# Branch order of the two roles, earlier PSUM copies and finer filler in an eight-core transformer layer

## The chip, the cores and the metric

The kernel runs on the 8 cores of one Trainium2 chip. All cores run one program; a test of the core's number sends even cores (0, 2, 4, 6) and odd cores (1, 3, 5, 7) into two different parts of it. The metric is the device time in microseconds (us) of the slowest core. TensorE (PE) does the matmuls, VectorE (DVE) the reductions and copies, ScalarE (ACT) the exponentials and most copies out of PSUM, GpSimd (POOL) and SyncE (SP) issue the DMAs. Cores 0 to 3 are die 0, cores 4 to 7 die 1.

## The reference

One transformer layer over 4 sequences of 2048 tokens with 2048 features and 16 heads:

```python
x = x + attn(layernorm(x))     # causal, 16 heads of 128, biases on Q, K, V and the output
x = x + ffn(layernorm(x))      # down(silu(gate(x)) * up(x)), hidden size 5632
# every ffn weight W = (wq - 128) * scale[row], wq integers 0..255
```

Two cores share a sequence. The even core computes its first 9 tiles of 128 tokens, the odd core its last 7. Because attention is causal, the odd core has to make K and V for all 16 tiles, the even core for 9 only. The even core has more rows in the output projection and the feed-forward part.

## The kernel before

What one core does is described by a `Role`: `ROLES[0]` for even cores, `ROLES[1]` for odd ones. Each engine has its own program (`sp_program`, `pe_program` and so on), in which an `If` on the core's number holds the even role's instructions and the `Else` behind it the odd role's. SP issues the loads of the first two tiles of x, and POOL those of the first weights, ahead of that test.

The stages of a core:

- **Opening.** SP loads x by tiles of 128 tokens. DVE makes the statistics and normalizes, PE transposes (L988), ACT copies the transposes to SBUF (L872), and PE projects V, K and Q of head 0 (L1034). `sp_share` holds back tile 2 of x until the third quarter of the V weights has landed (`wvl[2]`). ACT copies tile 1's transposes only behind its square root for tile 2's statistics, so the second part of the V projection waits for tile 2 of x.
- **Attention**, in slots. A slot k holds the query tiles listed in `qt`: three slots of two to four tiles for each head on even cores, seven slots of one tile on odd cores, where the widths are 2048 down to 1280 columns. In a slot PE computes the scores (L1076, mask L1078) after the previous slot's exponentials have read the same PSUM, DVE takes the row maxima (L617), ACT the exponentials (L893), DVE divides (L626, L629). PE transposes the previous slot's probabilities in up to two parts (L1093) into one PSUM bank, so part 1 must wait until DVE has copied part 0 out (L645). DVE does so in this order: maxima of slot k, copy of part 0 of slot k-1, division in slot k, copy of part 1 of slot k-1.
- **Filler.** Ahead of each of the two parts PE does "filler": projections for the next head (16 matmuls each, `NCH = 16`) and, in the last head, 14 of the 16 matmuls of an output tile (L1051), which DVE adds to x (L653). Filler is cut into halves of a projection and dealt out evenly by `fill_b`; positions are numbered two to a slot. Heads 13 and 14 have little of it, since V is finished by then. ACT copies each finished projection out of PSUM (K L880, Q L883, V L886), always behind the slot's exponentials; the projections use two PSUM banks in turn.
- **Attention output.** `pe_av` (L1110) multiplies the transposed probabilities with V for one group of query tiles. It stands at the end of a slot, and all groups use one PSUM bank, which ACT must have copied out (L901, `av_ev`) before the next group starts. On even cores groups 1 and 2 stand one behind the other at the end of the same slot.
- **Output projection** (L1134), layer norm, the first gate and up blocks (L1166), the further ones by a seven-product scheme (L1194, L1201), the down projection (L1243). After each tile of the latter DVE scales and adds (L780, L783), and SP stores it to y (L448). At the end SP waits for the last stores (L456), leaves the branch, and the program ends (L235).

Of the kernel before, what the change touches and what calls it, by code (L numbers as in the profile page):

```python
# [17 lines left out]
H = 16  # L18
# [11 lines left out]
class Role:  # L30
# [7 lines left out]
    groups: list  # L38
    av_slot: list
    vshare: list  # L40
    fa: list
    hw: int
    dparts: list

    def __post_init__(self):
# [28 lines left out]
        for k in range(self.nslot + 2):  # L74
            for f in self.avs(k):
                self.avn[f] = len(self.avn)
# [37 lines left out]

    def avs(self, k):

        out = []
        for g, s in enumerate(self.av_slot):
            h, r = divmod(k - s, self.ns)
            if r == 0 and 0 <= h < H:  # L120
                out.append((h, g))
        return out

    def fill_b(self):

        out = [[[], []] for _ in range(self.nslot + 2)]
        vs = [("v", b, i) for b in range(1, 4) for i in range(self.nt)]
        for h in range(H):
            if h < H - 1:
                fs = [("k", h + 1, p) for p in range(self.kp)] + [("q", h + 1, p) for p in range(self.qp)]  # L130
                n = self.vshare[h]
                fs, vs = fs + vs[:n], vs[n:]

                npos = 2 * self.ns if n else 2 * self.ns - 1
            else:
                fs = [("o", 0, tt) for tt in range(self.no)]
                npos = 2 * self.ns + 3
            units = [(f, half) for f in fs for half in range(2)]
            for pos in range(npos):
                k = h * self.ns + pos // 2  # L140
                out[k][pos % 2] += units[pos * len(units) // npos:(pos + 1) * len(units) // npos]
        return out

    def mm_at(self, s, name):

        return (s - 2) * len(self.outs) + self.outs.index(name) + 1

    def ends(self, k, pos):

        return [f for f, half in self.fb[k][pos] if half]  # L150


ROLES = [
    Role(first=0, no=9, nt=9, kw=384, qw=384,
         qt=[[8, 6], [7, 5, 1], [4, 3, 2, 0]], groups=[[6, 7, 8], [3, 4, 5], [0, 1, 2]], av_slot=[3, 4, 4],
         vshare=[2, 2, 2, 2, 1, 3, 2, 2, 2, 3, 2, 2, 2, 0, 0],
         fa=[[], [("v", 0, 0), ("v", 0, 1)], [], [("v", 0, 2)], [("v", 0, 3)], [("v", 0, 4)],
             [("v", 0, 5), ("k", 0, 0)], [("v", 0, 6), ("k", 0, 1)],
             [("v", 0, 7), ("q", 0, 0), ("q", 0, 1), ("k", 0, 2), ("q", 0, 2), ("v", 0, 8)]],
         hw=384, dparts=[0, 8, 18, 31, 44]),  # L160
    Role(first=9, no=7, nt=16, kw=512, qw=448,
         qt=[[6], [5], [4], [3], [2], [1], [0]], groups=[[3, 4, 5, 6], [0, 1, 2]], av_slot=[7, 8],
         vshare=[4, 3, 3, 3, 3, 4, 4, 4, 4, 4, 4, 4, 4, 0, 0],
         fa=[[], [("v", 0, 0), ("v", 0, 1)], [], [("v", 0, 2)], [("v", 0, 3)], [("v", 0, 4)],
# [3 lines left out]
         hw=448, dparts=[0, 12, 22, 33, 44]),  # L168
]
# [42 lines left out]
def build_nc():  # L212
# [22 lines left out]
    with ExitStack() as ctx:  # L235
# [667 lines left out]
        def act_share(a, r, m):  # L903
# [87 lines left out]

        def pe_proj_half(t, r, m, f, half):
            kind, h, part = f
            n = r.pj[f]
            if half == 0:
                if n >= 2:
# [14 lines left out]
            pe_proj_chunks(t, r, m, f, 8 * half, 8 * half + 8)  # L1011

# [24 lines left out]

        def pe_o_part_half(t, r, m, tt, half):
            n = r.npj + tt
            if half == 0:  # L1040
                if tt == 0:
# [11 lines left out]
            if half:  # L1053
                mm.then_inc(o_mm, 1)

        def pe_fill(t, r, m, units):
            for f, half in units:
                if f[0] == "o":
                    pe_o_part_half(t, r, m, f[2], half)
                else:  # L1060
                    pe_proj_half(t, r, m, f, half)

# [185 lines left out]
        def pe_share(t, r, m):  # L1248
# [11 lines left out]
            for i in range(2, r.nt):  # L1260
                pe_transpose_tile(t, m, i)
                for f in r.fa[i]:
                    pe_proj_half(t, r, m, f, 0)
                    pe_proj_half(t, r, m, f, 1)
            t.wait_ge(c_msk, 16)
            t.wait_ge(ln_ev, 2 * r.nt)
            for k in range(r.nslot + 2):
                if k < r.nslot:
                    pe_s(t, r, m, k)
                for part in range(2):  # L1270
                    pe_fill(t, r, m, r.fb[k][part])
                    if 1 <= k <= r.nslot and part < len(r.t_parts(k - 1)):
                        pe_tr(t, r, m, k - 1, part)
                for h, g in r.avs(k):
                    pe_av(t, r, m, h, g)
# [28 lines left out]
        def sp_program(s):  # L1304
# [3 lines left out]
            load_x(s, first, 1)  # L1308
            with s.If(s.partition_id() % 2 == 0):
                sp_share(s, ROLES[0], first)  # L1310
            with s.Else():
                sp_share(s, ROLES[1], last)

        def pool_program(g):
            load_wv(g, first, 0)
            with g.If(g.partition_id() % 2 == 0):
                pool_share(g, ROLES[0], first)
            with g.Else():
                pool_share(g, ROLES[1], last)

        def dve_program(v):
            with v.If(v.partition_id() % 2 == 0):
                dve_share(v, ROLES[0], first)
            with v.Else():
                dve_share(v, ROLES[1], last)

        def act_program(a):
            with a.If(a.partition_id() % 2 == 0):
                act_share(a, ROLES[0], first)
            with a.Else():  # L1330
                act_share(a, ROLES[1], last)
# [85 lines left out]
```

## Time and profile before

| | us |
|---|---|
| median of 3 runs (lowest, highest) | 1708.64 (1707.43, 2020.01) |
| time of the profiled execution | 1709.04 |
| its span, core 7, the slowest | 1707.5 |
| spans of the other odd cores | 1700.8 to 1702.9 |
| spans of the even cores | 1697.9 to 1699.3 |
| PE busy on core 7 | 1652.4 (97%) |
| DVE, ACT, POOL busy on core 7 | 994.8, 603.6, 112.7 |

The profiled execution's time is 1.5 us above the span of its slowest core; the span goes from a core's first instruction to its last. PE is the busy engine, so the span of a core is its PE work plus what PE waits for, plus what stands before PE's first and behind its last matmul.

### The profile page before, as it was taken

What the parts mean: (1) busy time and instruction counts of PE and PEld (TensorE: products, weight loads), DVE (VectorE), ACT (ScalarE), POOL (GpSimd) and SP (SyncE); (2) the same over time, 40 slices, a digit from 0 to 9 for tenths busy, and PEclk for the clock granted to TensorE, in tenths of its full rate; (3) what the DMA queues carried; (4) which work ended last, traced back from release to release, by engine and by line L of the source; (5) the groups of instructions that cost most, each with busy time, mean ns of one, the idle gap of its engine ahead of it and who ended that gap; (6) DMA issues with size and microseconds to landing.
All of it is one profiled execution on the core that took longest, in us unless ns stands there. A gap on an engine that the chain in (4) does not pass through costs nothing.

```text
span 1707.5 us, 25940 instructions; the slowest of 8 cores (1697.9 to 1707.5 us)
## 1 busy us (share of the span) xinstructions
PE 1652.4 (97%) x9504; PEld 850.3 (50%) x9504; DVE 994.8 (58%) x1391; ACT 603.6 (35%) x702; POOL 112.7 (7%) x165
## 2 busy tenths in 40 slices
PE   2999999999999999999889999999999999999998
PEld 1554555555555555555444545555555554444444
DVE  4745555555555555556745678888888886133211
ACT  1544343443344433334320435555555553000000
POOL 0000000000000000000042000000011000000000
PEclk8999999999999999999999999999999999999999
DMA  9625111031111401041383665555555565997810
GB/s 230 195 63 98 19 20 26 15 73 26 25 26 26 75 13 26 13 74 26 93 209 77 219 107 99 99 99 99 99 99 99 99 99 87 177 194 173 189 51 32
DMA packets 39347, 152.37 MB, mean 89 GB/s; under 512 B 4912, under 2 KB 4912, under 8 KB 33712
## 3 DMA queue, kind: packets, MB, share of 16 engines
q0 software_dynamic: 22608, 103.29, 35.2%
q1 hardware_dynamic: 16608, 47.33, 8.5%
q8 instruction: 83, 1.36, 0.3%
q14 instruction: 48, 0.39, 0.1%
HBM read 239.21 MB, written 14.68 MB: 149 GB/s over the span
## 4 chain that ended last, share of the span: by engine, by line
PE 92%; DVE 3%; issue 2%; DMA 2%; ACT 1%; DVEq 0%; POOL 0%; ACTq 0%; SPq 0%; POOLq 0%
PE PS L1034 30%; PE PS L1201 26%; PE PS L1243 16%; PE PS L1110 5%; PE PS L1134 4%; PE PS L1076 4%; PE PS L1093 4%; DVE SM L617 2%; PE PS L1166 1%; DMA AR<-wvp 1%; PE PS L988 1%; PE PS L1051 1%; ACT AR L893 1%; DMA AR<-x 0%; PE PS L1078 0%
## 5 line engine op out<-in xcount | busy, mean ns | idle before, releaser
L1034 PE MATMUL PS<-AR 128*128 128x512 bf16 (+1 forms) x2560 | 581.0, 377 | 7.4 <-ACT AR L872 7.4
L1201 PE MATMUL PS<-AR 128*128 128x448 bf16 x2352 | 445.2, 352 | 1.5 <-DVE AR L838 1.2
L1034 PEld LDWEIGHTS PS<-AR 128*128 128x128 bf16 x2560 | 242.9, 99 | 257.5 <-issue 16.1
L1201 PEld LDWEIGHTS PS<-AR 128*128 128x128 bf16 x2352 | 230.0, 98 | 216.7 <-issue 2.3
L893 ACT ACTIVATE AR<-PS,SM 128x2048 bf16<-128x2048 f32 (+6 forms) x112 | 184.5, 1648 | 311.1 <-DVE SM L617 311.1
L1243 PE MATMUL PS<-AR 128*128 128x512 bf16 x1232 | 266.1, 379 | 0.0
L617 DVE TENSOR_REDUCE SM<-PS 128x1 f32<-128x2048 f32 (+6 forms) x112 | 211.7, 1890 | 89.6 <-PE PS L1078 85.8
L645 DVE COPY AR<-PS 128x1024 bf16<-128x1024 bf16 x224 | 132.1, 590 | 161.9 <-PE PS L1093 161.4
L1243 PEld LDWEIGHTS PS<-AR 128*128 128x128 bf16 x1232 | 120.5, 98 | 145.3
L943 ACT ACTIVATE AR<-AR,SM 128x2048 bf16<-128x2048 bf16 x82 | 159.2, 1991 | 0.0
L1093 PEld LDWEIGHTS PS<-IDT,AR 128*128 128x128 bf16 x1456 | 99.7, 98 | 58.3 <-issue 11.0
L1093 PE MATMUL PS<-IDT,AR 128*128 128x128 bf16 x1456 | 118.3, 219 | 7.5 <-DVE AR L645 7.5
L948 ACT ACTIVATE AR<-PS 128x448 f32<-128x448 f32 x84 | 45.7, 544 | 213.2 <-PE PS L1201 212.0
L1076 PE MATMUL PS<-AR 128*128 128x512 bf16 (+3 forms) x400 | 97.0, 360 | 7.0 <-ACT AR L893 5.4
L780 DVE TENSOR_TENSOR PS<-PS,AR 128x512 f32<-128x512 f32 x28 | 19.5, 698 | 142.3 <-PE PS L1243 142.3
L1110 PE MATMUL PS<-AR 128*128 128x512 bf16 (+1 forms) x448 | 84.0, 339 | 0.5 <-issue 0.2
L629 DVE TENSOR_SCALAR AR<-AR,SM 128x2048 bf16<-128x2048 bf16 (+6 forms) x112 | 73.2, 653 | 13.1 <-DVE SM L626 1.4
L1134 PE MATMUL PS<-AR 128*128 128x512 bf16 x350 | 76.4, 379 | 1.1 <-ACT AR L901 1.1
L886 ACT ACTIVATE AR<-PS 128x512 bf16<-128x512 f32 x64 | 38.1, 595 | 81.9 <-PE PS L1034 81.9
L1110 PEld LDWEIGHTS PS<-AR 128*128 128x128 bf16 x448 | 42.4, 98 | 37.1 <-issue 0.9
L626 DVE RECIPROCAL SM<-SM 128x1 f32<-128x1 f32 x112 | 18.0, 160 | 72.5 <-ACT AR L893 72.5
L1134 PEld LDWEIGHTS PS<-AR 128*128 128x128 bf16 x350 | 34.0, 98 | 41.4 <-issue 1.3
(70 smaller groups left out, 1090.9 us busy)
## 6 DMA issues: line engine op xcount, KB each, us to landing
AR<-wgp POOLq DMA_DIRECT2D x44, 512.0 KB, 6.6
AR<-wup POOLq DMA_DIRECT2D x44, 512.0 KB, 6.9
AR<-x SPq DMA_DIRECT2D x16, 1024.0 KB, 6.4
AR<-wdp POOLq DMA_DIRECT2D x8, 1408.0 KB, 33.3
AR<-wvp POOLq DMA_DIRECT2D x16, 512.0 KB, 9.4
AR<-wkp POOLq DMA_DIRECT2D x16, 512.0 KB, 5.1
AR<-wqp POOLq DMA_DIRECT2D x16, 512.0 KB, 5.3
AR<-wop POOLq DMA_DIRECT2D x4, 2048.0 KB, 13.8
```

What stands on the lines that cost most here:

```text
L617: v.reduce_max(neg_max(k, i), psf[:, c0:c0 + r.width(j)], axis=AX.X, negate=True).then_inc(s_mx, 1)
L629: v.tensor_scalar_mul(p, p, row_rcp(k, i)).then_inc(s_sc, 1)
L645: v.tensor_copy(dst, src).then_inc(p_ev, 1)
L893: a.activation(m.pb[k % 2][:, c0:c0 + w], psf[:, c0:c0 + w], AF.Exp, bias=neg_max(k, i), scale=1.0, accum_out=row_sum(k, i)).then_inc(s_ex, 1)
L943: a.activation(w, w, AF.Identity, bias=sm(41)).then_inc(wr_cv[row], 1)
L1034: mm = t.matmul(out, lhs, rhs, start=(c == 0), stop=(c == NCH - 1))
L1076: t.matmul(psf[:, a0:a1], q, m.kb[h % 2][:, a0 - c0:a1 - c0], start=True, stop=a1 < c1)
L1093: mm = t.transpose(bank16(4)[:, col * 128:(col + 1) * 128], m.pb[k % 2][:, c0 + kt * 128:c0 + (kt + 1) * 128], IDT.ap())
L1110: mm = t.matmul(bank(5)[:, q0:gw], m.vt[h // 4 % 2][:, v0:v0 + 128], m.pt[g][:, kt * gw + q0:(kt + 1) * gw], start=(kt == 0), stop=(kt == ...
L1134: mm = t.matmul(bank(o_bank(n)), m.at[:, c0:c0 + 128], m.wo[dm][:, c * 512:(c + 1) * 512], start=(c == c1), stop=(c == NCH - 1))
L1201: mm = t.matmul(ring(j)[:, 0:r.hw], w[:, c * 128:(c + 1) * 128], h[:, c, :], start=(c == 0), stop=(c == 7))
L1243: mm = t.matmul(ring(j), m.a[k][:, tt * 128:(tt + 1) * 128], m.wd[dm % 2][p][:, (k - k0) * 512:(k - k0 + 1) * 512], start=(k == 0), stop=( ...
```

## The change

There are three edits. First, each engine's `If` now holds the odd role and the `Else` the even role. Second, in attention on both roles, ACT does some of the projections' copies earlier: those that end in the first position of a slot within its first 8 matmuls of filler go ahead of the slot's exponentials (`early`), the other ones of the first position behind the first tile's exponential (`middle`; with one tile in a slot, as on odd cores, that is where they stood). On even cores the attention output of group 1 moves from the end of its slot to directly behind the scores (`av_late=[True, False, True]`), and ACT's copy of it ahead of the slot's exponentials. Third, odd cores cut their filler into quarters instead of halves (`cut=4`).

```diff
-    def avs(self, k):
+    def avs(self, k, late):
...
-            if r == 0 and 0 <= h < H:
+            if r == 0 and 0 <= h < H and self.av_late[g] == late:
...
-            units = [(f, half) for f in fs for half in range(2)]
+            units = [(f, piece) for f in fs for piece in range(self.cut)]
...
+    def first_ends(self, k):
+
+        out, n = [], 0
+        for f, piece in self.fb[k][0]:
+            n += NCH // self.cut
+            if piece == self.cut - 1 and n <= 8 and f[0] != "o":
+                out.append(f)
+        return out
...
+         av_late=[True, False, True],
...
-         hw=384, dparts=[0, 8, 18, 31, 44]),
+         hw=384, dparts=[0, 8, 18, 31, 44], cut=2),
...
+         av_late=[True, True],
...
-         hw=448, dparts=[0, 12, 22, 33, 44]),
+         hw=448, dparts=[0, 12, 22, 33, 44], cut=4),
...
-        def act_exp(a, r, m, k):
+        def act_exp(a, r, m, k, between):
...
+                if i == 0:
+                    for f in between:
+                        act_proj(a, r, m, f)
...
             for k in range(r.nslot + 2):
+                for h, g in r.avs(k, False):
+                    act_av(a, r, m, h, g)
+                early = r.first_ends(k)
+                middle = [f for f in r.ends(k, 0) if f[0] != "o" and f not in early]
+                for f in early:
+                    act_proj(a, r, m, f)
                 if k < r.nslot:
-                    act_exp(a, r, m, k)
-                for f in r.ends(k, 0) + r.ends(k, 1):
-                    if f[0] != "o":
-                        act_proj(a, r, m, f)
-                for h, g in r.avs(k):
+                    act_exp(a, r, m, k, middle)
+                for f in ([] if k < r.nslot else middle) + [f for f in r.ends(k, 1) if f[0] != "o"]:
+                    act_proj(a, r, m, f)
+                for h, g in r.avs(k, True):
                     act_av(a, r, m, h, g)
...
-            for c in range(OH // 2 * half, OH // 2 * (half + 1)):
+            for c in range(OH * piece // r.cut, OH * (piece + 1) // r.cut):
...
                 if k < r.nslot:
                     pe_s(t, r, m, k)
+                for h, g in r.avs(k, False):
+                    pe_av(t, r, m, h, g)
...
-            with s.If(s.partition_id() % 2 == 0):
+            with s.If(s.partition_id() % 2 == 1):
+                sp_share(s, ROLES[1], last)
+            with s.Else():
                 sp_share(s, ROLES[0], first)
-            with s.Else():
-                sp_share(s, ROLES[1], last)
...
```

The other four engines' programs get the same exchange. Line numbers move: L1034 becomes L1055, L1076 L1097, L1078 L1099, L1093 L1114, L1110 L1131, L1051 L1072; on ACT L880 becomes L893, L883 L896, and the exponentials L893 become L906.

On PE of an odd core, the first two slots of head 0: scores and mask (L1076, L1078), filler (L1034), transposes (L1093). Before:

```order
L1076 MATMUL PS<-AR 128x512 x4
L1078 MATMUL PS<-MSK,IDT 128x128
L1034 MATMUL PS<-AR 128x512 x16
L1076 MATMUL PS<-AR 128x512 x3
L1076 MATMUL PS<-AR 128x384
L1078 MATMUL PS<-MSK,IDT 128x128
L1034 MATMUL PS<-AR 128x512 x16
L1093 MATMUL PS<-IDT,AR 128x128 x8
L1034 MATMUL PS<-AR 128x512 x8
L1093 MATMUL PS<-IDT,AR 128x128 x8
```

The same place on PE now:

```order
L1097 MATMUL PS<-AR 128x512 x4
L1099 MATMUL PS<-MSK,IDT 128x128
L1055 MATMUL PS<-AR 128x512 x20
L1097 MATMUL PS<-AR 128x512 x3
L1097 MATMUL PS<-AR 128x384
L1099 MATMUL PS<-MSK,IDT 128x128
L1055 MATMUL PS<-AR 128x512 x12
L1114 MATMUL PS<-IDT,AR 128x128 x8
L1055 MATMUL PS<-AR 128x512 x12
L1114 MATMUL PS<-IDT,AR 128x128 x8
```

Slot 0 has 20 matmuls of filler where it had 16; slot 1 keeps 24, as 12 and 12 where it had 16 and 8.

On ACT of an odd core, the last slots of head 14: exponentials of the slots with 1536, 1408 and 1280 columns, and the copies of K (BKS) and Q (BQS). Before:

```order
L893 ACTIVATE AR,SM<-PS,SM 128x1536
L880 ACTIVATE AR<-PS,BKS 128x512
L893 ACTIVATE AR,SM<-PS,SM 128x1408
L883 ACTIVATE AR<-PS,BQS 128x448
L893 ACTIVATE AR,SM<-PS,SM 128x1280
L883 ACTIVATE AR<-PS,BQS 128x448
L893 ACTIVATE AR,SM<-PS,SM 128x2048
```

The same place on ACT now:

```order
L893 ACTIVATE AR<-PS,BKS 128x512
L906 ACTIVATE AR,SM<-PS,SM 128x1536
L896 ACTIVATE AR<-PS,BQS 128x448
L906 ACTIVATE AR,SM<-PS,SM 128x1408
L896 ACTIVATE AR<-PS,BQS 128x448
L906 ACTIVATE AR,SM<-PS,SM 128x1280
L906 ACTIVATE AR,SM<-PS,SM 128x2048
```

Each copy has moved from behind its slot's exponential to ahead of it, so the last Q copy of the head no longer stands between this head's last exponential and the next head's scores.

On PE of an even core, slot 4, which holds the attention output (L1110) of head 0's groups 1 and 2. Before:

```order
L1076 MATMUL PS<-AR 128x256
L1078 MATMUL PS<-MSK,IDT 128x128
L1034 MATMUL PS<-AR 128x384 x24
L1093 MATMUL PS<-IDT,AR 128x128 x8
L1034 MATMUL PS<-AR 128x384 x16
L1093 MATMUL PS<-IDT,AR 128x128 x8
L1110 MATMUL PS<-AR 128x384 x4
L1110 MATMUL PS<-AR 128x256
L1110 MATMUL PS<-AR 128x128
L1110 MATMUL PS<-AR 128x384
L1110 MATMUL PS<-AR 128x256
L1110 MATMUL PS<-AR 128x128
```

The same place on PE now:

```order
L1097 MATMUL PS<-AR 128x256
L1099 MATMUL PS<-MSK,IDT 128x128
L1131 MATMUL PS<-AR 128x384 x4
L1131 MATMUL PS<-AR 128x256
L1131 MATMUL PS<-AR 128x128
L1055 MATMUL PS<-AR 128x384 x24
L1114 MATMUL PS<-IDT,AR 128x128 x8
L1055 MATMUL PS<-AR 128x384 x16
L1114 MATMUL PS<-IDT,AR 128x128 x8
L1131 MATMUL PS<-AR 128x384
L1131 MATMUL PS<-AR 128x256
L1131 MATMUL PS<-AR 128x128
```

Group 1's six matmuls now stand ahead of the slot's filler; group 2's three stay at its end.

## Rows read from the trace of the kernel before

**Rows 1.** Spans of the cores, with the mean granted TensorE clock

```profile
core 0: 1698.0 us, clock 0.995
...
core 5: 1702.9 us, clock 0.996
...
core 7: 1707.5 us, clock 0.994
```

**Rows 2.** PE's waits, core 7: who waited for whom, us in total, times, longest

```profile
PE PS L1093 <- DVE AR L645: 7.5, 7, 1.4
...
PE PS L1076 <- ACT AR L893: 5.4, 6, 2.5
```

**Rows 3.** Stretch of core 7: us; busy PE, PEld, DVE, ACT, POOL; clock; DMA

```profile
365.00:700.00 335.00, 335.00 (x2133) 179.31 (x2131) 183.09 (x240) 131.41 (x179) 9.51 (x18) 1.00 0.19 34
```

**Rows 4.** PE's waits, core 0

```profile
PE PS L1034 <- ACT AR L880: 15.9, 11, 1.5
PE PS L1110 <- ACT AR L901: 13.2, 16, 0.8
```

**Rows 5.** Timeline of the opening, core 7: start, us, what, idle before

```profile
13.17 0.06 DVE L786 MEMSET SM<- 128x1 f32 x1 [13.17 <-issue]
...
26.66 1.61 PE L1034 MATMUL PS<-AR 128*128 128x512 bf16 x4
...
35.64 9.08 PE L1034 MATMUL PS<-AR 128*128 128x512 bf16 x28 [7.36 <-ACT AR L872]
```

**Rows 6.** Timeline of the opening, core 0

```profile
4.82 0.06 DVE L786 MEMSET SM<- 128x1 f32 x1 [4.82 <-issue]
...
32.94 8.47 PE L1034 MATMUL PS<-AR 128*128 128x512 bf16 x28 [8.66 <-ACT AR L872]
```

**Rows 7.** Chain that ended last, core 7: start, us, what

```profile
22.25 8.10 DMA AR<-x
```

**Rows 8.** The same chain, core 0

```profile
21.24 6.41 DMA AR<-x
```

**Rows 9.** Timeline, last operation of DVE, core 0 and then core 7

```profile
1691.91 0.69 DVE L783 TENSOR_TENSOR AR<-AR,PS 128x512 f32<-128x512 f32 x1 [0.17 <-DVE PS L780]
...
1704.22 0.69 DVE L783 TENSOR_TENSOR AR<-AR,PS 128x512 f32<-128x512 f32 x1 [0.17 <-DVE PS L780]
```

**Rows 10.** The same view at core 0's end (last columns: clock, DMA share, GB/s)

```profile
1694.00:1694.50 0.50, 0.00 (x0) 0.00 (x0) 0.00 (x0) 0.00 (x0) 0.00 (x0) 0.50 0.46 168
...
1695.00:1695.50 0.50, 0.00 (x0) 0.00 (x0) 0.00 (x0) 0.00 (x0) 0.00 (x0) 0.50 0.05 16
...
1696.00:1696.50 0.50, 0.00 (x0) 0.00 (x0) 0.00 (x0) 0.00 (x0) 0.00 (x0) 0.50 0.04 16
```

**Rows 11.** The same at core 7's end

```profile
1706.50:1707.00 0.50, 0.00 (x0) 0.00 (x0) 0.00 (x0) 0.00 (x0) 0.00 (x0) 1.00 0.06 21
1707.00:1707.50 0.50, 0.00 (x0) 0.00 (x0) 0.00 (x0) 0.00 (x0) 0.00 (x0) 0.69 0.00 0
```

**Rows 12.** Timeline of PE in head 0, core 7

```profile
136.41 1.15 PE L1076 MATMUL PS<-AR 128*128 128x512 bf16 x4 [2.52 <-ACT AR L893]
...
137.46 5.11 PE L1034 MATMUL PS<-AR 128*128 128x512 bf16 x16
```

**Rows 13.** The same filler on core 1

```profile
134.85 3.62 PE L1034 MATMUL PS<-AR 128*128 128x512 bf16 x16
```

**Rows 14.** Timeline where head 14 begins, core 7: ACT, then PE

```profile
790.86 0.62 ACT L883 ACTIVATE AR<-PS,BQS 128x448 bf16<-128x448 f32 x1
...
791.63 1.02 PE L1076 MATMUL PS<-AR 128*128 128x512 bf16 x4 [0.67 <-ACT AR L883]
```

**Rows 15.** Timeline of PE in head 15, core 7

```profile
849.54 0.55 PE L1093 MATMUL PS<-IDT,AR 128*128 128x128 bf16 x7 [1.01 <-DVE AR L645]
...
865.61 0.38 PE L1093 MATMUL PS<-IDT,AR 128*128 128x128 bf16 x4 [1.35 <-DVE AR L645]
...
867.22 2.90 PE L1051 MATMUL PS<-AR 128*128 128x512 bf16 x7
```

More of the change, by code:

```diff
@@ L39 @@
     av_slot: list
+    av_late: list
     vshare: list
@@ L43 @@
     dparts: list
+    cut: int
     def __post_init__(self):
@@ L74, in __post_init__ @@
         for k in range(self.nslot + 2):
-            for f in self.avs(k):
+            for f in self.avs(k, False) + self.avs(k, True):
                 self.avn[f] = len(self.avn)
@@ L146, in mm_at @@
         return (s - 2) * len(self.outs) + self.outs.index(name) + 1
+    def first_ends(self, k):
[5 more added lines that the diff above has]
+        return out
     def ends(self, k, pos):
-        return [f for f, half in self.fb[k][pos] if half]
+        return [f for f, piece in self.fb[k][pos] if piece == self.cut - 1]
 ROLES = [
@@ L990, in pe_transpose_tile, with pe_proj_piece @@
                 mm.then_inc(ln_tr, 1)
[L992 removed]
+        def pe_proj_piece(t, r, m, f, piece):
             kind, h, part = f
             n = r.pj[f]
[L995 removed]
+            if piece == 0:
                 if n >= 2:
@@ L1036, in pe_proj_chunks, with pe_o_part_piece @@
                 mm.then_inc(pj_mm, 1)
-        def pe_o_part_half(t, r, m, tt, half):
+        def pe_o_part_piece(t, r, m, tt, piece):
             n = r.npj + tt
-            if half == 0:
+            if piece == 0:
                 if tt == 0:
@@ L1052, in pe_o_part_half @@
                               start=(c == 0), stop=(c == OH - 1))
-            if half:
+            if piece == r.cut - 1:
                 mm.then_inc(o_mm, 1)
         def pe_fill(t, r, m, units):
-            for f, half in units:
+            for f, piece in units:
                 if f[0] == "o":
-                    pe_o_part_half(t, r, m, f[2], half)
+                    pe_o_part_piece(t, r, m, f[2], piece)
                 else:
-                    pe_proj_half(t, r, m, f, half)
+                    pe_proj_piece(t, r, m, f, piece)
         def pe_s(t, r, m, k):
@@ L1262, in pe_share @@
                 for f in r.fa[i]:
-                    pe_proj_half(t, r, m, f, 0)
-                    pe_proj_half(t, r, m, f, 1)
+                    for piece in range(r.cut):
+                        pe_proj_piece(t, r, m, f, piece)
             t.wait_ge(c_msk, 16)
@@ L1273, in pe_share @@
                         pe_tr(t, r, m, k - 1, part)
-                for h, g in r.avs(k):
+                for h, g in r.avs(k, True):
                     pe_av(t, r, m, h, g)
@@ L1308, in sp_program @@
             load_x(s, first, 1)
-            with s.If(s.partition_id() % 2 == 0):
+            with s.If(s.partition_id() % 2 == 1):
+                sp_share(s, ROLES[1], last)
+            with s.Else():
                 sp_share(s, ROLES[0], first)
-            with s.Else():
-                sp_share(s, ROLES[1], last)
         def pool_program(g):
             load_wv(g, first, 0)
-            with g.If(g.partition_id() % 2 == 0):
+            with g.If(g.partition_id() % 2 == 1):
+                pool_share(g, ROLES[1], last)
+            with g.Else():
                 pool_share(g, ROLES[0], first)
-            with g.Else():
-                pool_share(g, ROLES[1], last)
         def dve_program(v):
-            with v.If(v.partition_id() % 2 == 0):
+            with v.If(v.partition_id() % 2 == 1):
+                dve_share(v, ROLES[1], last)
+            with v.Else():
                 dve_share(v, ROLES[0], first)
-            with v.Else():
-                dve_share(v, ROLES[1], last)
         def act_program(a):
-            with a.If(a.partition_id() % 2 == 0):
+            with a.If(a.partition_id() % 2 == 1):
+                act_share(a, ROLES[1], last)
+            with a.Else():
                 act_share(a, ROLES[0], first)
-            with a.Else():
-                act_share(a, ROLES[1], last)
         def pe_program(t):
-            with t.If(t.partition_id() % 2 == 0):
+            with t.If(t.partition_id() % 2 == 1):
+                pe_share(t, ROLES[1], last)
+            with t.Else():
                 pe_share(t, ROLES[0], first)
-            with t.Else():
-                pe_share(t, ROLES[1], last)
         block = E(nc.Block())
```

2 lines of the change are left out of this document (1 added, 1 removed).

## The prediction, made before the changed kernel ran

> **What bounds the kernel now.** I read the spans of all cores first. The odd cores end last: core 7 has 1707.5 us, core 5 has 1702.9, while core 0 has 1698.0 [rows 1]. So only what reaches the odd cores counts. They run one tile per slot and keep both attention outputs late, so of the three edits they get the exchanged branch, the early copies and the quarters.
>
> Then I read how busy PE is on core 7. Over the 335 us from 365 to 700, which are heads 5 to 12, PE is busy for all 335 us at full clock (1.00, which is 2.4 GHz) [rows 3]. No edit of order can gain anything there. Next come PE's waits over the whole execution: 7.5 us for DVE's copy of part 0 of the transposes and 5.4 us for the exponentials [rows 2]. These, and a 7.4 us wait in the opening [rows 5], are nearly all there is to win. On core 0 the two waits that its edits aim at are larger: 15.9 us for the K copy and 13.2 us for the copy of attention output group 1 [rows 4]. But core 0 ends 9.5 us ahead of core 7, so winning them is worth nothing in the metric.
>
> **The branch, in the opening.** On core 7 DVE's first instruction comes at 13.17 us, on core 0 at 4.82 [rows 5, 6]. The far branch costs DVE 8.4 us while its instructions are being fetched beside the first loads. That looks like the prize, but follow what releases PE. Its 28 matmuls of V start at 35.64 on core 7 and at 32.94 on core 0 [rows 5, 6]. Tile 2 of x lands at 22.25 + 8.10 = 30.35 on core 7 and 21.24 + 6.41 = 27.65 on core 0 [rows 7, 8]. The difference is 5.29 us on both: statistics, square root, and ACT's copy of tile 1 behind it. So PE is released by the load of tile 2, not by DVE's late start. Of the 4 matmuls that the late start delays, the last ends at 26.66 + 1.61 = 28.3 us on core 7, ahead of even core 0's release [rows 5]. That bounds the gain below at 0. Above, it is 35.64 - 32.94 = 2.7 us, if core 7's late tile 2 comes wholly from the instruction fetches among its loads. I take 0.5, near the lower end, because SP's far jump is long over when it issues tile 2. The same cover hides the far start on even cores.
>
> **The branch, at the end.** The role in the `If` must jump over the other one to get out. Core 0's last DVE operation ends at 1691.91 + 0.69 = 1692.6 and its span at 1698.0: 5.4 us. On core 7 it is 1704.22 + 0.69 = 1704.9 and 1707.5: 2.6 us [rows 1, 9]. Both store one last tile in between. The stretches show what differs: on core 0 the store's traffic is over by about 1694.5, and then single small transfers follow at 1695.0 to 1695.5 and at 1696.0 to 1696.5, with nothing else to move [rows 10]. On core 7 the traffic ends in the stretch from 1706.5 and the span 0.5 to 1 us later, with none of them [rows 11]. I read the small ones as fetches of instructions for the jump. Odd cores now get this tail: +2.8 us (5.4 - 2.6), and nothing covers it, since SP is the last engine. The other engines end earlier, and their exits lie beside SP's last store.
>
> The Trainium skill, page "Runtime: NRT & Kernel Launch", section "Instruction fetch mechanics", says that a taken branch stalls for a fetch only where its target is outside the two blocks that the engine holds. By that rule SP's exit might be free if the jumped part were short enough, and the sum would then be 2.8 us lower. The trace prices the jump over the odd part, 5.4 against 2.6 us; the even part that is now jumped is the longer one, with 36 stores where the other has 28.
>
> **Quarters, head 0.** PE waits 2.52 us for the first exponential of head 0, and the next 16 matmuls take 5.11 us [rows 12]; on core 1 they take 3.62 [rows 13]. Slot 0 now has 4 matmuls more. At 3.62 / 16 = 0.22 us each [rows 13] they fill 0.9 us of the wait and are missing later in the head, where PE is busy throughout: -0.9 us. The wait shrinks to 1.6 us. The 5.11 is a spell at the lower clock (1.2 GHz) right behind the idle 2.52 us. Waits of 1.01 us and less in head 15 were not followed by it, one of 1.35 was, on core 7 (the 7 matmuls at 867.22 take 2.90 instead of 7 x 0.22 = 1.5) [rows 15]. So the bound is 0 below and 5.11 - 3.62 = 1.5 above. I take 1.0: -1.0 us.
>
> **Quarters, heads 1 to 12.** Nothing, since PE has no idle time there [rows 3]. What is moved is the same number of matmuls, and no wait is added: a projection still starts 16 matmuls after the one whose bank it follows.
>
> **Quarters and early copies, heads 13 and 14.** Slot 0 gets 4 matmuls more and slot 3 has 4 fewer. Slot 0's length is set by DVE (maxima of 2048 columns, then the copy of part 0), and from slot 2 on each slot waits for the row of maxima, exponentials, division and copy. So neither moves: 0. But at the head's end PE waits 0.67 us for the Q copy, which starts at 790.86 behind the exponential [rows 14]. Now it stands ahead of it. The Q projection ends only about when the maxima do, so the copy puts the exponential back by 0.2 to 0.3 us of its 0.62. I take a gain of 0.3 us for each of two heads: -0.6 us. If the copy were to cost all of its time, it would be 0.
>
> **Quarters, head 15.** The filler here is parts of 3 and 4 matmuls instead of 7. Slot by slot there were 7, 14, 7, 14, 14, 7, 14, 14, 7 and now are 10, 11, 10, 14, 11, 10, 14, 11, 7. Slots 2 to 6 run at DVE's and ACT's pace, with waits such as 1.01 us in slot 2 and 1.35 us in slot 5 [rows 15], so what goes into them is free: 3 each into slots 2 and 5. Slots 1 and 7 run at PE's pace and lose 3 each: 2 x 3 x 0.22 = -1.3 us. DVE's additions fall in the same slots as before.
>
> **The sum**, against the profiled execution's 1709.0 us (span 1707.5 and 1.5 around it; the median is 1708.6): -0.5 + 2.8 - 0.9 - 1.0 - 0.6 - 1.3 = -1.5, so 1707.5 us.
>
> **Even cores.** Their waits of 15.9 and 13.2 us [rows 4] should go almost wholly, and their tail shortens by 2.8: 1698.0 - 29.1 - 2.8 = 1666 at best. Group 1's output now waits, directly behind the scores, for DVE's last copy of the slot before; at a little under 1 us in 16 heads that gives back up to 16 us, to 1682. Queued behind it on PE are the slot's filler and transposes, but even at 1682 the cores stay hidden behind the odd ones.
>
> **Rivals.**
> - *The exit costs more than the quarters give* (slower). If the low clock in head 0 and the opening stay as they are and the copies put back the exponentials by as much as they free, what is left is +2.8 - 0.9 - 1.3 = +0.6, and with head 15 limited by DVE +1.9: 1709.6 to 1710.9 us. For it: the tail is the one term with the same size on all four cores of each kind. Against it: the waits that are filled are there in the trace. It decides once the gains in attention are under 2.8 us. Chance 0.27.
> - *The early DVE start does pay.* With tile 2 as early as on core 0, another 2.2 us go, and the low clock behind the 1.35 us wait, worth 2.90 - 1.5 = 1.4, may go too: 1707.5 - 3.6 = 1703.9. For it: core 0's 27.65 against 30.35. Against it: PE's release tracks the load to 0.01 us. Chance 0.12.
> - *The exit is free*, the skill's rule with a short part: the sum in my rows is 1709.0 - 4.3 = 1704.7 us. Against it are core 0's small transfers. Chance 0.05.
> - *The even cores come to end last.* That needs group 1's output to wait (1707.5 - 1666) / 16 = 2.6 us in every head, so chance 0.01.
> - My forecast, 1705.5 to 1709.5: chance 0.55.
>
> The range from 1704.0 to 1711.0 takes in the first rival and touches the second. About 2% (34 us) can be told from no change by a measurement of this kernel. No case comes near it: faster 0.01, within 0.98, slower 0.01.
>
> **What would show each step.** Odd cores: DVE's first instruction near 5 us, yet V's 28 matmuls still 5.3 us behind tile 2 of x; 5.4 us from DVE's last operation to the span's end, and 2.6 on even cores; a wait of about 1.6 us in head 0 and 16 matmuls behind it in 3.6; the wait for the Q copy gone. Even cores: spans of 1666 to 1682 us. The prediction is wrong if an odd core's span has moved by over 5 us, or if the tails have not changed places.

## The result, and the profile after

| | before | after |
|---|---|---|
| median (lowest, 11 runs each), us | 1708.64 (1707.37) | 1704.16 (1702.03) |
| profiled execution, us | 1709.04 | 1702.53 |
| spans of the odd cores | 1700.8 to 1707.5 | 1698.1 to 1701.0 |
| spans of the even cores | 1697.9 to 1699.3 | 1662.6 to 1668.5 |

The ratio is 0.9973, with a 95% interval from 0.9962 to 0.9984: about 4.6 us less, within 2%. Executions in which one die's clock was held down (up to 2039 us) count in the two medians of the table, and are left out of every ratio, and of every mean and median further down; without them the two medians are 1708.50 and 1703.48 us.

The prediction named 1707.5 us and a range from 1704.0 to 1711.0. The median of the table, 1704.16, lies in the range by 0.2 us, 3.3 us under the forecast; the 1703.48 lies 0.5 us below the range. So the time stands at the range's lower bound. Spans after, as in [rows 1]:

```profile
core 0: 1668.5 us, clock 0.997
core 1: 1700.1 us, clock 0.995
...
core 5: 1700.9 us, clock 0.999
...
core 7: 1701.0 us, clock 0.996
```

**Opening, core 7** (timeline, as [rows 5]):

```profile
4.88 0.06 DVE L799 MEMSET SM<- 128x1 f32 x1 [4.88 <-issue]
...
22.44 1.91 PE L1055 MATMUL PS<-AR 128*128 128x512 bf16 x4
...
35.37 7.82 PE L1055 MATMUL PS<-AR 128*128 128x512 bf16 x28 [11.01 <-ACT AR L885]
```

The load of tile 2 on the chain that ended last, core 7 (as [rows 7]):

```profile
22.02 8.06 DMA AR<-x
```

DVE starts 8.3 us earlier, and the 28 matmuls only 0.3 us earlier: the wait of 7.36 us became one of 11.01. They still start 35.37 - 30.08 = 5.29 us behind the landing of tile 2. But the 28 take 7.82 us instead of 9.08, so less of them ran at the lower clock. Stretches of core 7, before and then after:

```profile
48.00:52.00 4.00, 4.00 (x24) 2.23 (x23) 3.72 (x10) 1.94 (x2) 0.00 (x0) 0.57 0.98 248
```

```profile
38.70:60.00 21.30, 19.28 (x147) 10.88 (x146) 16.64 (x32) 11.01 (x17) 0.53 (x1) 1.00 0.87 248
```

Before, the clock fell a second time, to a mean of 0.57 from 48 to 52 us; after, it is 1.00 from 38.7 us on.

**Head 0, core 7** (timeline of PE, as [rows 12]):

```profile
133.11 0.97 PE L1097 MATMUL PS<-AR 128*128 128x512 bf16 x4 [1.66 <-ACT AR L906]
...
133.97 2.75 PE L1055 MATMUL PS<-AR 128*128 128x512 bf16 x12
```

The wait is 0.86 us shorter, and the filler behind it takes 2.75 / 12 = 0.23 us a matmul, full clock (2.4 GHz), on all four odd cores. Before, it took 5.11 / 16 = 0.32.

**PE's waits**, core 7 (as [rows 2]) and then core 0 (as [rows 4]):

```profile
PE PS L1097 <- ACT AR L906: 7.2, 11, 1.7
...
PE PS L1114 <- DVE AR L658: 4.5, 7, 1.0
```

```profile
PE PS L1097 <- ACT AR L906: 0.9, 2, 0.4
PE PS L1131 <- ACT AR L917: 0.8, 1, 0.8
PE PS L1055 <- ACT AR L893: 0.6, 1, 0.6
```

On core 7, 3.0 us of waits for part 0's copy went, and, on balance, 1.8 us of waits for exponentials came. On core 0 the 15.9 and the 13.2 us are down to 0.6 and 0.8.

**The end** (timeline of DVE, its last operation, core 7 and then core 0; and stretches of core 7, as [rows 9 to 11]):

```profile
1694.84 0.69 DVE L796 TENSOR_TENSOR AR<-AR,PS 128x512 f32<-128x512 f32 x1 [0.17 <-DVE PS L793]
...
1664.75 0.69 DVE L796 TENSOR_TENSOR AR<-AR,PS 128x512 f32<-128x512 f32 x1 [0.17 <-DVE PS L793]
```

```profile
1697.50:1698.00 0.50, 0.00 (x0) 0.00 (x0) 0.00 (x0) 0.00 (x0) 0.00 (x0) 0.54 0.00 0
1698.00:1698.50 0.50, 0.00 (x0) 0.00 (x0) 0.00 (x0) 0.00 (x0) 0.00 (x0) 0.50 0.07 16
1698.50:1699.00 0.50, 0.00 (x0) 0.00 (x0) 0.00 (x0) 0.00 (x0) 0.00 (x0) 0.50 0.07 16
```

Core 7 now ends 1701.0 - 1695.5 = 5.5 us behind DVE, core 0 1668.5 - 1665.4 = 3.1. The two small transfers behind the store are on the odd core now.

### The profile page after: what moved, and what is told of

The parts are those of the page before. It is cut to its first block, busy times and chain, and to the rows that moved or that the text cites. A ratio compares the mean times of both kernels' runs of the same rounds, so it can differ in the third digit from the quotient of the medians.

```text
span 1701.0 us, 25945 instructions; the slowest of 8 cores (1662.6 to 1701.0 us)
## 1 busy us (share of the span) xinstructions
PE 1646.3 (97%) x9504; PEld 847.5 (50%) x9504; DVE 996.1 (59%) x1391; ACT 605.0 (36%) x702; POOL 112.8 (7%) x165
## 4 chain that ended last, share of the span: by engine, by line
PE 93%; DVE 2%; ACT 2%; DMA 2%; issue 1%; POOL 0%; DVEq 0%; ACTq 0%; SPq 0%; POOLq 0%
PE PS L1055 31%; PE PS L1222 26%; PE PS L1264 16%; PE PS L1131 5%; PE PS L1097 5%; PE PS L1155 4%; PE PS L1114 4%; PE PS L1187 1%; ACT AR L906 1%; DVE SM L630 1%; DMA AR<-wvp 1%; PE PS L1009 1%; DMA AR<-x 0%; PE PS L1099 0%; PE PS L1072 0%
## 5 line engine op out<-in xcount | busy, mean ns | idle before, releaser
L1055 PE MATMUL PS<-AR 128*128 128x512 bf16 (+1 forms) x2560 | 577.6, 375 | 11.0 <-ACT AR L885 11.0
L1055 PEld LDWEIGHTS PS<-AR 128*128 128x128 bf16 x2560 | 241.7, 98 | 257.9 <-issue 14.6
L1222 PEld LDWEIGHTS PS<-AR 128*128 128x128 bf16 x2352 | 230.0, 98 | 216.7 <-issue 2.3
L906 ACT ACTIVATE AR<-PS,SM 128x2048 bf16<-128x2048 f32 (+6 forms) x112 | 184.2, 1645 | 175.7 <-DVE SM L630 175.7
L1264 PEld LDWEIGHTS PS<-AR 128*128 128x128 bf16 x1232 | 120.5, 98 | 145.3
L1114 PEld LDWEIGHTS PS<-IDT,AR 128*128 128x128 bf16 x1456 | 99.2, 98 | 57.4 <-issue 10.6
L1114 PE MATMUL PS<-IDT,AR 128*128 128x128 bf16 x1456 | 117.8, 219 | 4.9 <-DVE AR L658 4.5
L1097 PE MATMUL PS<-AR 128*128 128x512 bf16 (+3 forms) x400 | 96.9, 360 | 7.4 <-ACT AR L906 7.2
L1131 PE MATMUL PS<-AR 128*128 128x512 bf16 (+1 forms) x448 | 84.0, 339 | 0.3
L893 ACT ACTIVATE AR<-PS,BKS 128x512 bf16<-128x512 f32 x64 | 43.7, 683 | 62.9 <-PE PS L1055 62.9
L1131 PEld LDWEIGHTS PS<-AR 128*128 128x128 bf16 x448 | 42.4, 98 | 36.9 <-issue 0.7
```

The costliest lines, as they stand in the source:

```text
L1055: mm = t.matmul(out, lhs, rhs, start=(c == 0), stop=(c == NCH - 1))
L1097: t.matmul(psf[:, a0:a1], q, m.kb[h % 2][:, a0 - c0:a1 - c0], start=True, stop=a1 < c1)
L1114: mm = t.transpose(bank16(4)[:, col * 128:(col + 1) * 128], m.pb[k % 2][:, c0 + kt * 128:c0 + (kt + 1) * 128], IDT.ap())
L1131: mm = t.matmul(bank(5)[:, q0:gw], m.vt[h // 4 % 2][:, v0:v0 + 128], m.pt[g][:, kt * gw + q0:(kt + 1) * gw], start=(kt == 0), stop=(kt == ...
L1222: mm = t.matmul(ring(j)[:, 0:r.hw], w[:, c * 128:(c + 1) * 128], h[:, c, :], start=(c == 0), stop=(c == 7))
L1264: mm = t.matmul(ring(j), m.a[k][:, tt * 128:(tt + 1) * 128], m.wd[dm % 2][p][:, (k - k0) * 512:(k - k0 + 1) * 512], start=(k == 0), stop=( ...
```

## A measure for the experiments

The spans of one kernel's odd cores differ by some us from one execution to the next. Nearly all of that lies ahead of head 0's scores, which begin between 122 and 129 us on odd cores, and in the low-clock stretches behind waits. I therefore cut a core's span into three: the start (to the first scores of head 0), the body (from there to the end of DVE's last operation) and the tail. The body is 1569.48 to 1569.57 us on all odd cores of the changed kernel. The kernel before and branch_alone, whose bodies hold the same work, differ by more: 1572.14 and 1571.73 us on their cores without a low-clock stretch. So I read nothing from a difference in the body under 0.5 us. Before, the body is 1572.14 on core 1, 1573.95 and 1574.03 on cores 3 and 5, and 1575.56 on core 7.

Within the body, the first mask matmul of each head marks the head. Between heads 2 and 3 of core 1 the timeline of PE has, before and after:

```profile
219.75 0.22 PE L1078 MATMUL PS<-MSK,IDT 128*128 128x128 bf16 x1
...
265.51 0.22 PE L1078 MATMUL PS<-MSK,IDT 128*128 128x128 bf16 x1
```

```profile
217.07 0.22 PE L1099 MATMUL PS<-MSK,IDT 128*128 128x128 bf16 x1
...
262.60 0.22 PE L1099 MATMUL PS<-MSK,IDT 128*128 128x128 bf16 x1
```

That is 45.76 us, and 45.53. All heads of core 1 read so (us; body without and with low-clock stretches, over the odd cores; the kernels are those of the next sections):

| kernel | filler, copies | head 0 | 1 to 4, each | 5 to 12, each | 13 + 14 | body |
|---|---|---|---|---|---|---|
| before | halves, late | 46.19 | 45.76 | 48.99 | 79.00 | 1572.1; to 1575.6 |
| branch_alone | halves, late | 47.87 | 45.77 (one 45.94) | 48.99 | 78.51 | 1571.7; to 1575.1 |
| halves | halves, early | 47.88 | 45.94 (one 46.12) | 48.99 | 79.23 | none without; 1574.6 to 1576.6 |
| late_copies | quarters, late | 45.63 | 45.54 | 49.29 (head 12 49.57) | 78.72 | 1572.3 to 1572.5 |
| after | quarters, early | 45.33 | 45.54 | 48.99 | 78.90 | 1569.5 |
| more_fill | quarters, early | 43.60 | 45.54 | 48.99 | 79.02 | 1568.0 |

Head 0 of 47.9 us holds a low-clock stretch of 1.7 us.

## Experiments on the branch

**branch_alone**: the kernel before with the exchange on all five engines and nothing else.

```diff
-            with s.If(s.partition_id() % 2 == 0):
-                sp_share(s, ROLES[0], first)
-            with s.Else():
+            with s.If(s.partition_id() % 2 == 1):
                 sp_share(s, ROLES[1], last)
+            with s.Else():
+                sp_share(s, ROLES[0], first)
```

> The kernel before with the first edit alone: all five engines hold the odd role in the If. Theory A (what the near branch gives an odd core in the opening is small, 0.5 to 1.5 us, and the exit over the even role costs 2.8 us): 1708.6 + 2.8 - 1.0 = 1710.4 us, odd cores 5.4 us from DVE's last operation to the end of the span, the wait of 2.5 us in head 0 and the low clock behind it unchanged. Theory B (the near branch is worth 3.3 us in the opening, as core 7 showed it between the two kernels): 1708.6 + 2.8 - 3.3 = 1708.1 us, with the start of the projections of tile 6 at 60.2 us on core 7 and the first group of 28 matmuls in 7.8 us.

Measured: 1707.73 us, ratio 1.000 (0.9991 to 1.0009). The tail is 5.3 to 5.5 us on the odd cores. So the exchange alone gives the opening what it takes at the end. The mean span of the odd cores, over all executions, is 1704.5 us against 1704.0 for the kernel before (each good to 0.3): 0.5 - 2.8 = -2.3 us for the start. Theory A's 1.0 was too small.

**old_branch**: the changed kernel with the exchange undone on all five engines (the reverse of that diff).

> The changed kernel with the first edit undone on all five engines; early copies, moved attention output and quarters stay. Theory A (near start small, exit 2.8 us): 1704.2 - 2.8 + 1.0 = 1702.4 us, head 0 as in the changed kernel (a wait of 1.7 us, full clock behind it), tails of 2.6 us on odd cores. Theory B (near start worth 3.3 us): 1704.2 - 2.8 + 3.3 = 1704.7 us.

Measured: 1702.02 us, ratio 0.9964 (0.9952 to 0.9977). The mean span of the odd cores is 1698.9 us against 1700.5 for the changed kernel: with 2.8 for the tail, the near branch is worth 1.2 us at the start here. The body is 1569.5 to 1569.7: the branch has no part in it. So the exchange costs this kernel 2.8 - 1.2 = 1.6 us, and the other edits alone are the better version.

**sp_far**: the changed kernel with the exchange undone on SP alone.

```diff
-            with s.If(s.partition_id() % 2 == 1):
-                sp_share(s, ROLES[1], last)
-            with s.Else():
+            with s.If(s.partition_id() % 2 == 0):
                 sp_share(s, ROLES[0], first)
+            with s.Else():
+                sp_share(s, ROLES[1], last)
```

> The changed kernel with the exchange undone on SP alone; the other four engines keep the odd role in the If. Theory A and B alike, if the tail is SP's jump over the even role: 1704.2 - 2.8 = 1701.4 us, 2.6 us from DVE's last operation to the end on odd cores, the opening as in the changed kernel. Rival (the exit is not SP's but that of the other engines, or SP's late start puts tile 2 of x back by as much): 1704.2 us, with a tail of 5.4 us, or with tile 2 landing 2.8 us later.

Measured: 1701.35 us, ratio 0.9962 (0.9949 to 0.9975). Core 7's span is 1699.8 us, and DVE's last operation there:

```profile
1696.55 0.69 DVE L796 TENSOR_TENSOR AR<-AR,PS 128x512 f32<-128x512 f32 x1 [0.17 <-DVE PS L793]
```

1699.8 - 1697.2 = 2.6 us. The tail is SP's alone: it is 2.7 to 2.9 us shorter with one engine's branch. The mean span of the odd cores is 1697.8 us, 2.7 less than the changed kernel's, so the start gives nothing back.

**exit_hidden**: the changed kernel, where SP leaves the branch ahead of the last store's end and waits for it in code that both roles share.

```diff
+                if n == nd - 1:
+                    for i in range(nx):
+                        s.wait_ge(yst[i], 16 * len(range(i, nd - 1, nx)))
                 s.wait_ge(d_ev, n + 1)
...
-                            in_=m.xs[n % nx]).then_inc(yst[n % nx], 16)
+                            in_=m.xs[n % nx]).then_inc(fin if n == nd - 1 else yst[n % nx], 16)
...
-            for i in range(nx):
-                s.wait_ge(yst[i], 16 * len(range(i, nd, nx)))
...
             with s.If(s.partition_id() % 2 == 1):
                 sp_share(s, ROLES[1], last)
             with s.Else():
                 sp_share(s, ROLES[0], first)
+            s.wait_ge(fin, 16)
```

> The changed kernel with the wait for the last store of y moved behind the branch, into code that both roles share, on a semaphore of its own; the stores before it are waited for ahead of it. SP then leaves its role while the last store is under way. If the jump's fetch runs beside the store: 1704.2 - 2.8 = 1701.4 us, and the even cores keep their 2.9 us. Rival (the fetch is behind the store in the same queues, or the end of the program has a fetch of its own that comes after the wait): 1704.2 us, the tail stays at 5.4 us. Half of it hidden would be 1702.8 us.

Measured: 1700.81 us, ratio 0.9960 (0.9947 to 0.9973), tails of 3.8 to 3.9 us on odd cores. Stretches of core 7's end:

```profile
1696.50:1697.00 0.50, 0.00 (x0) 0.00 (x0) 0.00 (x0) 0.00 (x0) 0.00 (x0) 0.83 0.41 139
1697.00:1697.50 0.50, 0.00 (x0) 0.00 (x0) 0.00 (x0) 0.00 (x0) 0.00 (x0) 0.50 0.00 0
1697.50:1698.00 0.50, 0.00 (x0) 0.00 (x0) 0.00 (x0) 0.00 (x0) 0.00 (x0) 0.50 0.06 16
```

One small transfer is left behind the store where there were two. So half of the jump's price was hidden, 1.5 of 2.8 us in the tail. What the second transfer is for was not tried.

**dve_far** and **dve_near** ask whether the start's gain comes from DVE's own early first instruction. The first undoes the exchange on DVE alone, the second keeps it on DVE alone.

> The changed kernel with the exchange undone on DVE alone. Between kernels with and without the near branch the odd cores' spans, without the tail, differed by 1.2 to 2.3 us on average. Theory A (this comes from DVE's own late start of 11 to 14 us instead of 4 to 5): mean span of the odd cores 1700.5 + 1.7 = 1702.2 us, time 1704.2 + 1.7 = 1705.9 us. Theory B (it comes from the instruction fetches of all engines among the first loads, of which DVE's are one part in five): 1700.5 + 0.3 = 1700.8 us, time 1704.5 us.

> The changed kernel with the odd role far on SP, POOL, ACT and PE, as before, and near on DVE alone: the other half of the same question, with the tail of 2.6 us. The kernel with all five far measured 1702.2 us, with a mean span of 1698.9 us on odd cores. Theory A (DVE's own start): 1698.9 - 1.7 = 1697.2 us of mean span, 1700.5 us in all. Theory B (fetches of all engines): 1698.6 us, 1701.9 us in all. A rival to both (PE's and ACT's late starts hold DVE's work up anyway): DVE's first instruction near 5 us, but no gain in the span.

Measured: dve_far 1704.21 us, ratio 0.9978 (0.9968 to 0.9989), mean span of odd cores 1701.4; dve_near 1702.03, ratio 0.9965 (0.9951 to 0.9979), mean span 1698.6. DVE's first instruction comes at 13.0 to 14.4 us in the one and at 4.5 to 6.3 in the other. Its near branch is thus worth 0.9 us beside near neighbours (1701.4 - 1700.5) and 0.3 beside far ones (1698.9 - 1698.6), each good to about 0.4. Neither theory holds: DVE's own start may be part of the gain, and it isn't all. How the rest is shared among the other engines' fetches stays open.

## Experiments on the filler and the copies

**halves**: the changed kernel with `cut=2` on odd cores.

```diff
-         hw=448, dparts=[0, 12, 22, 33, 44], cut=4),
+         hw=448, dparts=[0, 12, 22, 33, 44], cut=2),
```

> The changed kernel with odd cores' filler cut into halves again (cut=2). From the start of head 0's first scores to DVE's last operation an odd core of the changed kernel takes 1569.5 us. Theory A (quarters are worth 0.9 us of filler in head 0, 1.3 us in head 15, and take the low clock away behind the wait of head 0, 1.5 to 1.7 us on most odd cores): 1571.7 us on a core whose 16 matmuls of head 0 take 3.6 us, and 1573.2 to 1573.5 on one where they take 5.1 to 5.3; in all 1704.2 + 3.5 = 1707.7 us. Theory B (the low clock comes and goes by chance, the early copies did the rest): at most 1704.2 + 2.2 = 1706.4 us, with the low clock as often in the changed kernel as here.

Measured: 1709.97 us; the ratio is 1.0011 (1.0000 to 1.0022). With the early copies, and without the quarters, the kernel is at best as fast as before. The low clock is behind head 0's wait on all four odd cores, and in head 15 on cores 1 and 3. The timeline of PE on core 1 shows both places:

```profile
132.51 0.97 PE L1097 MATMUL PS<-AR 128*128 128x512 bf16 x4 [2.52 <-ACT AR L906]
...
133.38 5.30 PE L1055 MATMUL PS<-AR 128*128 128x512 bf16 x16
...
862.79 0.38 PE L1114 MATMUL PS<-IDT,AR 128*128 128x128 bf16 x4 [1.35 <-DVE AR L658]
...
864.62 3.15 PE L1072 MATMUL PS<-AR 128*128 128x512 bf16 x7
```

Theory A's 1707.7 is too low still: without its low-clock stretch the body of core 7 would be 1573.2 us (1574.93, less 47.87 - 46.19 in head 0), 1.1 more than the 1572.1 of before. Heads 1 to 4 give 0.9 of it: they take 45.94 us, one of them 46.12, instead of 45.76. So with halves the early copies cost about 1.1 us.

**late_copies**: the changed kernel with no early copies on odd cores.

```diff
-            if piece == self.cut - 1 and n <= 8 and f[0] != "o":
+            if piece == self.cut - 1 and n <= 8 and f[0] != "o" and self.first == 0:
```

> The changed kernel with no early copies on odd cores: every copy of a projection stands behind the slot's exponential, as before; quarters stay. From head 0's first scores to DVE's last operation: by the prediction's term (0.3 us for each of heads 13 and 14) 1569.5 + 0.6 = 1570.1 us; by the traces of the two kernels (waits for exponentials took the place of the wait for the Q copy) 1569.5 + 0.2 = 1569.7 us; a rival, that the early copy costs more than it gives: under 1569.5 us.

Measured: bodies of 1572.3 to 1572.5 us on the four odd cores, 2.9 above the changed kernel; the profiled time is 1706.74. None of the three expectations comes near. The time is in a place that none of them named: heads 5 to 11 take 49.29 us each, 0.30 more, and head 12 takes 0.58 more, 2.7 us in all. Head 7, slot 2, on core 1 (timeline, ACT and PE):

```profile
471.44 1.75 ACT L906 ACTIVATE AR<-PS,SM 128x1792 bf16<-128x1792 f32 x1 [2.36 <-DVE SM L630]
...
472.09 2.95 PE L1055 MATMUL PS<-AR 128*128 128x512 bf16 x12
...
473.19 0.68 ACT L893 ACTIVATE AR<-PS,BKS 128x512 bf16<-128x512 f32 x1
```

The same slot in the changed kernel:

```profile
470.39 0.69 ACT L893 ACTIVATE AR<-PS,BKS 128x512 bf16<-128x512 f32 x1 [1.09 <-PE PS L1055]
471.65 1.76 ACT L906 ACTIVATE AR<-PS,SM 128x1792 bf16<-128x1792 f32 x1 [0.57 <-DVE SM L630]
```

```profile
472.30 2.65 PE L1055 MATMUL PS<-AR 128*128 128x512 bf16 x12
```

With quarters, a projection ends after the first 4 matmuls of this slot. The one after next takes its PSUM bank 16 matmuls later, within the 12 that start at 472.09. ACT takes the copy only behind the exponential, at 473.19, and is done at 473.87; the 12 take 2.95 us instead of 2.65. With the early copy the bank is free at 471.1. The quarters do bring a new wait into heads 5 to 12, and the early copy is what removes it.

**head0_halves**: head 0 alone dealt out by halves, all else as in the changed kernel.

```diff
+            ends = [pos * len(units) // npos for pos in range(npos + 1)]
+            if h == 0 and self.cut == 4:
+                ends = [2 * (pos * (len(units) // 2) // npos) for pos in range(npos + 1)]
             for pos in range(npos):
                 k = h * self.ns + pos // 2
-                out[k][pos % 2] += units[pos * len(units) // npos:(pos + 1) * len(units) // npos]
+                out[k][pos % 2] += units[ends[pos]:ends[pos + 1]]
```

> The changed kernel with head 0 alone dealt out by halves, as before (16 matmuls of filler in slot 0); all later heads keep quarters. Theory A: the wait in head 0 is 2.5 us again, the filler behind it runs at the lower clock on two or three of the four odd cores, and from head 0's first scores to DVE's last operation it takes 1569.5 + 0.9 = 1570.4 us without that spell and 1571.9 to 1572.1 with it. Theory B (the low clock has nothing to do with the length of that wait): 1570.4 us on all odd cores.

Measured: bodies of 1570.57, 1570.32, 1572.03 and 1572.27 us. Theory A holds on all four. In the timeline of PE, the 16 matmuls behind the wait, core 1 and then core 5:

```profile
131.49 3.62 PE L1058 MATMUL PS<-AR 128*128 128x512 bf16 x16
...
130.84 5.30 PE L1058 MATMUL PS<-AR 128*128 128x512 bf16 x16
```

**more_fill**: SP far, as in sp_far, and 28 matmuls of filler in head 0's first slot.

```diff
+            ends = [pos * len(units) // npos for pos in range(npos + 1)]
+            if h == 0 and self.cut == 4:
+                ends = [e + (2 if 2 <= pos <= 11 else 1 if 12 <= pos <= 13 else 0) for pos, e in enumerate(ends)]
             for pos in range(npos):
                 k = h * self.ns + pos // 2
-                out[k][pos % 2] += units[pos * len(units) // npos:(pos + 1) * len(units) // npos]
+                out[k][pos % 2] += units[ends[pos]:ends[pos + 1]]
```

> A version meant to be faster than both: the changed kernel with SP's exchange undone (as in the run before that did that alone, 1701.5 us) and, in head 0 of odd cores, 28 matmuls of filler in slot 0 instead of 20, taken from the last slots of that head. Theory A (PE's remaining wait of 1.66 us in slot 0 is filled, and PE has no other idle time in heads 0 to 12): from head 0's first scores to DVE's last operation 1569.5 - 1.6 = 1567.9 us, and 1701.5 - 1.6 = 1699.9 us in all. Rival (slots 5 and 6 of head 0, with 4 matmuls fewer each, then run at DVE's pace): 1569.5 us, 1701.5 in all.

Measured: 1698.61 us, ratio 0.9944 (0.9924 to 0.9964), bodies of 1567.97 to 1568.01 us as theory A has them. It is the fastest version here. Timeline of PE, core 7, where no wait is left between the filler and the next scores:

```profile
125.54 6.21 PE L1058 MATMUL PS<-AR 128*128 128x512 bf16 x28
131.67 0.97 PE L1100 MATMUL PS<-AR 128*128 128x512 bf16 x4
```

## Why the prediction was right and wrong

By its own terms, for odd cores:

| term | forecast | measured |
|---|---|---|
| opening | -0.5 | -1.2 to -2.3 on average, -3.3 on core 7 |
| exit jump | +2.8 | +2.7 to 2.9 |
| head 0, filler | -0.9 | -0.86 (-0.56 in late_copies) |
| low clock behind waits | -1.0 | -1.7 on cores 3, 5 and 7, 0 on core 1, and about 1.7 more on core 7 |
| heads 1 to 12 | 0 | -0.9 |
| heads 13, 14 | -0.6 | -0.1, within their scatter of 0.5 |
| head 15, filler | -1.3 | -0.7 |

**Right.** What bounds the kernel: the odd cores still end last. The exit: sp_far shows that it is SP's jump, of 2.8 us. The Trainium skill, page "Runtime: NRT & Kernel Launch", section "Instruction fetch mechanics", says that a branch to a target outside what the engine holds must fetch before it goes on; the small transfers that appear and vanish with the tail agree with it, and the rival of a free exit is out. On core 0 the tail shortened by 2.3 us only, from 5.4 to 3.1. The filler of head 0 was right to 0.1 us. PE's release in the opening does follow tile 2 of x and not DVE: it stays 5.29 us behind the landing, with 11.01 us of wait where DVE starts early.

**Mis-sized: the low clock.** The term was 1.0 us, between 0 and 1.5, for head 0 alone. Each such stretch costs up to 1.7 us (5.30 - 3.62), and the changed kernel has none in its body. The second place, behind the wait of 1.35 us in head 15, stood in the second rival with 1.4 us, as a matter that "may go too". But the head-15 term itself fills that wait: 3 matmuls more go into slot 5, and no wait in its slots is over 0.71 us now. It belonged in the sum. Both stretches fell on core 7, which set the time of the profiled execution: there they are 3.4 of the 6.5 us.

**Mis-sized: the opening.** The step was "I take 0.5, near the lower end". By branch_alone and old_branch it is 1.2 to 2.3. On core 7, which gained 3.3 us, the landing of tile 2 explains 0.3. The rest is behind it: 1.3 in the same 28 matmuls (7.82 us instead of 9.08), and the second fall of the clock, which is gone. The release time was followed, and the clock after it was not; the bound of 2.7 us above was too low for this core. That much is one execution of one core. Over the traces, the 28 matmuls start at 34.4 us on mean and head 0's scores at 126.8 with all engines far (before and old_branch, 8 odd cores), at 33.7 and 125.3 with all near (six kernels, 24 odd cores). So of 1.5 us (good to about 0.6) about half is an earlier tile 2, as the bound had it, and half comes behind it. Why tile 2 lands earlier was not tried.

**Wrong: heads 1 to 12.** The step was "Nothing, since PE has no idle time there", and its row covers heads 5 to 12 only. Heads 1 to 4 had 0.22 us of waits each, too short for the wait list: ahead of the scores that follow five transposes PE's starts lie 251.76 - 251.34 = 0.42 us apart, and after the change 249.71 - 249.43 = 0.28; ahead of those that follow seven it is 0.48 and then 0.39. "No wait is added" was also no property of the quarters: late_copies shows 0.30 us of wait in each of heads 5 to 11, and 0.58 in head 12.

**Wrong: what the early copies are for.** I gave them 0.6 us in heads 13 and 14, and nothing elsewhere. There it was 0.1, and not even that is shown, since branch_alone, with the same attention as before, has 78.5 instead of 79.0 us for these heads: the wait for the Q copy went, and waits for the exponential, which now stands behind a copy, came. Their worth is 2.9 us (late_copies), nearly all of it in heads 5 to 12 and only together with the quarters; with halves they cost about 1.1. So the two edits don't add up: quarters alone leave the body without low-clock stretches where it was (1572.4 against 1572.1) and only take these stretches away, early copies alone lengthen it, and both shorten it by 2.6 us. The forecast's terms for them add up to 0.9 + 0.6 + 1.3 = 2.8 us, and that is luck: heads 1 to 4 gave 0.9 us where heads 13 to 15 fell short by 1.1.

**Mis-sized: head 15**, which gave 0.7 of the 1.3 us. Filling slots 2 and 5 was free, as forecast. The step that failed is "Slots 1 and 7 run at PE's pace and lose 3 each". The timeline of PE on core 1 has, in slot 1 before and then after:

```profile
837.70 1.67 PE L1051 MATMUL PS<-AR 128*128 128x512 bf16 x7
839.21 0.61 PE L1093 MATMUL PS<-IDT,AR 128*128 128x128 bf16 x8
```

```profile
833.50 1.67 PE L1072 MATMUL PS<-AR 128*128 128x512 bf16 x7
835.36 0.61 PE L1114 MATMUL PS<-IDT,AR 128*128 128x128 bf16 x8 [0.19 <-DVE AR L658]
```

The same 7 matmuls and the wait behind them take 1.86 us where they took 1.51: with 3 matmuls fewer ahead of part 0 of the transposes, part 1 comes before DVE has copied part 0 out, and waits. Slot 1 is 0.30 us shorter instead of 0.65. In slot 7 the same happens ahead of its first transposes (0.34 us shorter).

**Even cores** came out at 1662.6 to 1668.5 us, the lower end of 1666 to 1682 and below. The wait that might have given back up to 16 us is not among core 0's waits, where the attention output has 0.8 us in all.

**Of the rivals**, "the early DVE start does pay" gave 1703.9 us and had a chance of 0.12. Its number is nearest, since its two parts are the opening and the low clock behind 1.35 us. Its mechanism is not what happened on core 7, where tile 2 landed 0.3 us earlier and not 2.7, and DVE's start as such is only part of the cause.

## What to carry to other kernels

Where two roles share a program by a branch, decide it for each engine by its two ends: what its far start delays, and what its exit jump stands behind. Here the engine that issues the last store wants the far branch. When a wait can be filled, price the low clock behind it as well as the wait, on every core that can end last. And two edits on one buffer cycle (how filler is cut, when its bank is copied out) are to be priced together, and in every head, also where the list of waits is empty.

## What the runs showed of the hardware

- SP's jump out of the near branch costs odd cores 2.8 us at the end, with nothing else to move: 5.2 to 5.5 us of tail against 2.6 to 2.7 without it. On even cores the tail is 5.3 to 5.7 us against 2.9 to 3.5. DVE's first instruction comes at 11.1 to 14.8 us from the far branch, beside the first loads, and at 3.4 to 6.5 from the near one.
- The same wait of 2.52 us in head 0 was followed by a stretch at the lower clock (1.2 GHz) on 12 of 16 odd cores (before, branch_alone, halves, head0_halves). The wait of 1.66 us at the same place was followed by none on 28 cores of seven kernels. Yet the wait of 1.35 us in head 15 was, on 4 of 12, and where the quarters leave 0.71 us of it, on none of 36. So the length of the last wait alone doesn't decide it. The Trainium skill, page "TensorE: Matmul & The Clock Gate", section "Part 1: The HAM clock gate (the "warmup" mystery)", warns that the number of slow matmuls differs between runs of one kernel. Here it differs already between the cores of one execution: in the kernel before, the 16 matmuls behind the same wait take 3.62 us on core 1 and 5.11 to 5.30 on cores 3, 5 and 7.
